# Hough votes in three chunks of ten angles, back-projection over boxes of met pixels, tiles brought by GpSimd's DMA queue

### Which function is being tuned?

```python
# x: (8, 128, 32, 32); vote: (1024 pixels, 89 rho rows * 30 angles), a 0/1 matrix, one rho row per pixel and angle
y     = conv1x1(x, W_to, b_to)                                  # 128 -> 32 channels
total = maximum(vote.sum(axis=0), 1.0)
ht    = einsum('bcp,pq->bcq', relu(y), vote) / total            # Hough transform
z     = conv over rho only, 9 taps, 32 -> 32 channels (ht) + b_filt
z     = relu(batchnorm(z))                                      # statistics over all 8 images
iht   = einsum('bcq,pq->bcp', relu(z), vote) / 32               # back-projection
h2    = conv3x3(concat([y, iht]), W_cat) + b_cat
x     = batchnorm(x + conv1x1(h2, W_from, b_from))              # statistics over all 8 images
...                                                             # then a Haar block on the core's own image
```

### What was edited?

The same Hough columns are cut another way. The three chunks are ten neighbouring angles each, with all 48 rho rows; a pixel block's product runs from the first to the last row that it meets at those ten angles. Totals are made per chunk, by matmuls with 128 output partitions instead of 32, and the clamp to 1 and the reciprocal run on VectorE over the whole [128, 480] of a chunk; the division comes ahead of the spread. ScalarE then takes the high part straight from the spread's PSUM banks. The z statistics are read from PSUM. VectorE transposes z in 32x32 blocks where TensorE did before. The back-projection runs over 3 chunks x 4 windows of 12 rows x 2 image halves, each over the box of pixels met (two of the 24 are empty). The tiles come by three transfers of GpSimd's queue, issued once the last votes have landed, which write fp32r from fp32; VectorE's three roundings of tiles go. The pieces are 17 of 1024 columns instead of 15 of 1040, and all VectorE looks come behind the back-projection. Cut to its core:

```diff
-NCH = RB
+NCH = 3
+NA = NTH // NCH
+NWIN = 4
+WB = NBLK // NWIN
+CROWS = NROW * NA                       # 48 * 10 = 480
 # gpsimd
+pool.wait_ge(sem(f"votes_in{NCH - 1}_1"), 16)
+for c in range(NCH):
+    pool.dma_start(tiles[:, TCH[c]:TCH[c + 1]], ins["votet"][:, TCH[c]:TCH[c + 1]]) \
+        .then_inc(sem(f"tiles_in{c}"), 16)
 # tensor
-for t in range(RB):
-    hough(0, t)
-vote_totals()
-spread(0)
-warm_ones(WARM_SPREAD[0])
+for c in range(NCH):
+    hough(0, c, 0)
+    vote_totals(c)
+    hough(0, c, 1)
+warm_ones(WARM_SPREAD, RT_BANKS[1])      # 2 matmuls
+spread(0)                                # waits for ht_norm of all three chunks
 rho_conv(0)
 rho_conv(1)
 project_in(1, [(j, h) for h in range(2) for j in range(J)])
-rho_conv(2)
+rho_conv(2, terms=((0, 0), (1, 0)))
 transposes_r(1)
-rho_conv(3)
-for t in range(RB):
-    hough(1, t)
+rho_conv(2, terms=((0, 1),))
+for c in range(NCH):
+    hough(1, c, 0)
+    hough(1, c, 1)
+rho_conv(3)
 spread(1)
-transposes(0, 0) ... transposes(1, 2)    # 24 on TensorE
-for t in range(RB):
-    for r in range(NR):
-        product(0, t, r)
+for w in range(NWIN):
+    for r in range(NR):
+        product(0, w, r)                 # over BOXES[c][w][r]
 # vector, first group
+def total_of(c):
+    dve.wait_ge(sem("total_ps"), c + 1)
+    link(V.tensor_scalar(rtot[:, c, :], bank[TOTAL_BANKS[c]][:, 0:CROWS], 1.0, None, ALU.max))
+    link(V.reciprocal(rtot[:, c, :], rtot[:, c, :]))
+def ht_norm(g, c):
+    dve.wait_ge(sem("hough_ps"), NCH * g + c + 1)
+    ...
+    V.tensor_tensor(ht[:, :, CSEG * c:CSEG * c + CSEG].rearrange("p t (b a) -> p b t a", a=NA),
+                    by_row(bank[HOUGH_BANKS[c]][:, 0:CROWS]), by_row(rtot[:, c, :]), ALU.mult) \
+        .then_inc(sem("ht_norm"), 1)
-link(V.transpose(totalT[:, :], bank[TOTAL_BANK][:, 0:TOTCOLS]))
-link(V.tensor_scalar(tot_col[:, :], totalT[:, ::32], 1.0, None, ALU.max))
-link(V.reciprocal(tot_col[:, :], tot_col[:, :]))
-V.transpose(total[:, :], tot_col[:, :].unsqueeze(2).to_broadcast([128, TOTCOLS // 32, 32])) \
-    .then_inc(sem("total_ok"), 1)
+round_votes(*ROUND_DVE[1])
+total_of(0)
+round_votes(*ROUND_DVE[2])
+ht_norm(0, 0)
+for c in range(1, NCH):
+    total_of(c)
+    ht_norm(0, c)
 # vector, back-projection
-round_tiles(0)
+z_transpose(0)
+for m in range(G * NCH):
+    if m + 1 < G * NCH:
+        z_transpose(m + 1)
+    zT_lo(m)
```

More of the change, by code:

```diff
@@ L43, with pixel_rows @@
 NBLK = -(-(2 * REACH + 1) // RB)
-ROW1 = ROW0 + RB * NBLK
-SEG = NBLK * NTH
-NOUT = NBLK + 2
-ZSEG = NOUT * NTH
-NCH = RB
+NROW = RB * NBLK
+NCH = 3
+NA = NTH // NCH
+NWIN = 4
+WB = NBLK // NWIN
+CSEG = NBLK * NA
+SEG = NCH * CSEG
+NOUT = NBLK + 2
+CZ = NOUT * NA
+ZSEG = NCH * CZ
+CROWS = NROW * NA
+WQ = WB * NA
+assert WQ <= 32 and NWIN * WB == NBLK and NCH * NA == NTH
 BR, BC = 16, 8
 NR, NC = HH // BR, WW // BC
-def kept_blocks():
+def pixel_rows():
     angle = np.arange(NTH) * (np.pi / 2 / NTH)
@@ L56, in kept_blocks, with kept_rows @@
     rho = (j[:, :, None] - (WW - 1) / 2) * np.cos(angle) + ((HH - 1) / 2 - i[:, :, None]) * np.sin(angle)
-    row = np.round(rho).astype(int).reshape(NR, BR, NC, BC, NTH).transpose(0, 2, 1, 3, 4).reshape(KP, -1) + REACH
+    return np.round(rho).astype(int) + REACH
+def kept_rows():
+    row = pixel_rows().reshape(NR, BR, NC, BC, NCH, NA).transpose(4, 0, 2, 1, 3, 5).reshape(NCH, KP, -1)
     kept = []
-    for t in range(RB):
-        met = [r[r % RB == t] // RB for r in row]
+    for met in row:
@@ L61, in kept_blocks, with met_boxes @@
         span = [[int(m.min()), int(m.max()) + 1] for m in met]
         span[int(np.argmin([a for a, _ in span]))][0] = 0
-        span[int(np.argmax([b for _, b in span]))][1] = NBLK
+        span[int(np.argmax([b for _, b in span]))][1] = NROW
         kept.append(span)
     return kept
-KEPT = kept_blocks()
+def met_boxes():
+    window = pixel_rows().reshape(NR, BR, WW, NCH, NA) // (WB * RB)
+    boxes = []
+    for ch in range(NCH):
+        boxes.append([])
+        for w in range(NWIN):
+            boxes[-1].append([])
+            for r in range(NR):
+                met = (window[r, :, :, ch] == w).any(2)
+                ys, xs = np.where(met.any(1))[0], np.where(met.any(0))[0]
+                box = (int(ys[0]), int(ys[-1]) + 1, int(xs[0]) // 2 * 2, int(xs[-1]) // 2 * 2 + 2) if len(ys) else None
+                boxes[-1][-1].append(box)
+    return boxes
@@ L71 @@
+KEPT = kept_rows()
+BOXES = met_boxes()
 CHOFF, KOFF = [], []
 _o = 0
-for _t in range(RB):
+for _span in KEPT:
     CHOFF.append(_o)
     KOFF.append([])
-    for _a, _b in KEPT[_t]:
+    for _a, _b in _span:
         KOFF[-1].append(_o)
-        _o += (_b - _a) * NTH
+        _o += (_b - _a) * NA
 CHOFF.append(_o)
[L80 to L83, removed]
-BEYOND = B * (NRHO - RB * NOUT) * NTH / RB
-NWIN = 3
-WBLK = NBLK // NWIN
-WROWS = WBLK * NTH
@@ L91 @@
[L91 to L110, removed]
@@ L111 @@
-assert all(met_columns(*TILES[0], r) == (0, NC) for r in range(NR))
-TOTCOLS = -(-SEG // 32) * 32
-WARM_START, WARM_RT, WARM_SPREAD, WARM_V, WARM_NORM, WARM_L1 = 4, 1, (3, 2), 3, 11, (1, 1, 3, 2, 4)
+NVOTE = _o
+TOFF, TCH = [], []
+_o = 0
+for _ch in range(NCH):
+    TCH.append(_o)
+    TOFF.append([])
+    for _w in range(NWIN):
+        TOFF[-1].append([])
+        for _box in BOXES[_ch][_w]:
+            TOFF[-1][-1].append(_o)
+            if _box:
+                _o += (_box[1] - _box[0]) * (_box[3] - _box[2])
@@ new lines, with both_kept @@
+TCH.append(_o)
+NTILE = _o
+def both_kept():
+    hough = np.zeros((KP, 128, NRHO, NTH), bool)
+    back = np.zeros((HH, WW, NRHO, NTH), bool)
+    for ch in range(NCH):
+        a = slice(NA * ch, NA * ch + NA)
+        for k, (lo, hi) in enumerate(KEPT[ch]):
+            hough[k, :, ROW0 + lo:ROW0 + hi, a] = True
+        for w in range(NWIN):
+            rows = slice(ROW0 + RB * WB * w, ROW0 + RB * WB * (w + 1))
+            for r, box in enumerate(BOXES[ch][w]):
+                if box:
+                    back[BR * r + box[0]:BR * r + box[1], box[2]:box[3], rows, a] = True
+    back = back.reshape(NR, BR, NC, BC, NRHO, NTH).transpose(0, 2, 1, 3, 4, 5).reshape(KP, 128, NRHO, NTH)
+    return hough & back
@@ L191, in new @@
             return at(name, shape, dt, place(n))
[L194 to L202, removed]
+        r_raw = place(4 * NVOTE)
+        r_votes = place(4 * NVOTE)
+        r_tiles = place(4 * NTILE)
+        r_q = place(4 * 2 * B * ZSEG)
+        r_z = place(4 * B * NCH * 128)
+        r_ht = place(4 * RB * SEG)
+        r_rtot = place(4 * NCH * CROWS)
+        r_rest = base[0]
+        assert 4 * RB * SEG >= 2 * 4 * J * 128 and 4 * NCH * CROWS >= 4 * PIECE
+        r_sb = new("r_sb", [128, NPIX])
+        early = [new(f"early_piece{n}", [128, PIECE]) for n in range(EARLY)]
         X = new("X", [128, B, NPIX])
@@ L207, in hough_haar_program @@
         pad = new("pad", [128, G, HH + 2, WW + 2])
[L208 to L230, removed]
@@ L231, in hough_haar_program @@
-        h2 = at("h2", [128, J, 512], F32, r_ring)
-        devs = at("devs", [128, 2, NPIX], F32, r_raw)
+        pad_i = new("pad_i", [128, G, HH + 2, WW + 2])
+        raw = at("raw", [128, NVOTE], F32, r_raw)
+        ring = at("ring", [128, NVOTE], F32R, r_votes)
+        tiles = at("tiles", [128, NTILE], F32R, r_tiles)
+        ht4 = at("ht4", [128, 2, B, NCH, CZ], F32R, r_q)
+        zT = at("zT", [128, G, NCH, 2, NWIN, J, CW], F32R, r_q)
+        assert 4 * 2 * G * NCH * NWIN * J * CW <= 4 * 2 * B * ZSEG - 4 * 4 * C
@@ new lines, in hough_haar_program @@
+        z = at("z", [128, B, NCH, NWIN, 32], F32, r_z)
+        ht = at("ht", [128, RB, SEG], F32, r_ht)
+        zt = at("zt", [128, 2, J, NWIN, CW], F32, r_ht)
+        rtot = at("rtot", [128, NCH, CROWS], F32, r_rtot)
+        pieces = [*early]
+        pieces += [at(f"piece_raw{n}", [128, PIECE], F32, r_raw + 4 * PIECE * n) for n in range(RAW_SLOTS)]
+        pieces += [at("piece_r_sb", [128, PIECE], F32, r_rest)]
+        pieces += [at(f"piece_votes{n}", [128, PIECE], F32, r_votes + 4 * PIECE * n) for n in range(VOTE_SLOTS)]
@@ L234, in hough_haar_program @@
+        pieces += [at("piece_rtot", [128, PIECE], F32, r_rtot)]
+        pieces += [at(f"piece_z{n}", [128, PIECE], F32, r_z + 4 * PIECE * n) for n in range(Z_SLOTS)]
+        assert len(pieces) == max(SLOTS) + 1 and VOTE_SLOTS * PIECE <= NVOTE and Z_SLOTS * PIECE <= B * NCH * 128
+        h2 = at("h2", [128, J, 512], F32, r_tiles)
+        devs = at("devs", [128, 2, NPIX], F32, r_tiles + 4 * J * 512)
+        assert 4 * J * 512 + 4 * 2 * NPIX <= 4 * NTILE
         wto = new("wto", [128, CW])
@@ L251, in hough_haar_program @@
         vsq = new("vsq", [128, B])
-        rest = new("rest", [128, NCH + NLOOK])
-        inexact = new("inexact", [128, NCH + NLOOK + 1])
+        rest = new("rest", [128, NLOOK])
+        inexact = new("inexact", [128, NLOOK + 1])
         bn1 = new("bn1", [128, 4])
@@ L267, in later @@
             return t
[L270 to L294, removed]
```

(197 more changed lines are left out.)

416 lines of the change are left out of this document (180 added, 236 removed).

### What did one profiled run look like?

How to read it: one execution, slowest core, us unless ns; L and a number is a source line. 1 busy time by engine, 2 the same in 40 slices (tenths; PEclk the granted TensorE clock), 3 DMA queues, 4 the chain that set the end, 5 groups by cost and what they waited for, 6 DMA issues and landing times.

```text
span 130.9 us, 2813 instructions; the slowest of 8 cores (129.0 to 130.9 us)
## 1 busy us (share of the span) xinstructions
PE 112.8 (86%) x1177; PEld 78.0 (60%) x1177; DVE 64.4 (49%) x146; ACT 55.1 (42%) x101; POOL 18.4 (14%) x47
## 2 busy tenths in 40 slices
PE   7858998988999979989999999999987888897700
PEld 4312398748499949834488868866733235684500
DVE  0015596497653156758994600050017997422480
ACT  0040357606462124456993330082013998642500
POOL 7400000000000000000000000001029200391391
PEclk9999999999999999999999999999999999999995
DMA  6599999999999999999999994000000000000004
GB/s 25 179 304 310 296 313 297 340 327 210 227 205 216 381 349 203 200 214 218 320 378 282 286 319 160 5 0 5 5 0 0 5 0 0 0 0 0 5 8 165
DMA packets 6485, 22.12 MB, mean 169 GB/s; under 512 B 1109, under 2 KB 1501, under 8 KB 6109
## 3 DMA queue, kind: packets, MB, share of 16 engines
q1 hardware_dynamic: 6325, 21.77, 58.8%
q10 hardware_dynamic: 144, 0.13, 0.3%
HBM read 21.37 MB, written 0.52 MB: 167 GB/s over the span
## 4 chain that ended last, share of the span: by engine, by line
PE 55%; DMA 11%; DVE 9%; issue 7%; ACT 6%; SPq 6%; POOL 3%; POOLq 1%; DVEq 0%
PE psum L684 14%; PE psum L608 13%; DMA raw<-votec 11%; PE psum L597 7%; PE psum L555 7%; SPq L407 4%; ACT devs L983 3%; PE psum L529 3%; PE psum L670 2%; PE psum L754 2%; PE psum L520 1%; PE psum L769 1%; SPq L411 1%; DVE zst L1138 1%; POOL lifted L373 1%
## 5 line engine op out<-in xcount | busy, mean ns | idle before, releaser
L555 PE MATMUL psum<-ring,rT 128*128 128x180 f32 (+4 forms) x128 | 15.8, 279 | 0.8 <-ACT ring L848 0.7
L555 PEld LDWEIGHTS psum<-ring,rT 128*128 128x128 f32 x128 | 15.0, 191 | 1.5 <-issue 1.2
L597 PE MATMUL psum<-ht,w_rho_r 128*128 128x360 f32 (+1 forms) x72 | 13.1, 334 | 0.8 <-ACT ht L848 0.7
L597 PEld LDWEIGHTS psum<-ht,w_rho_r 128*128 128x128 f32 x72 | 11.9, 188 | 2.4 <-issue 1.9
L529 PE MATMUL psum<-rT 128*128 128x512 f32 x37 | 11.5, 426 | 1.5 <-DVE X L1268 1.3
L492 POOL PARTITION_ALL_REDUCE inexact<-rest x1 | 0.6, 563 | 84.6 <-ACT image_piece L880 84.6
L684 PE MATMUL psum<-tiles_later,zT 120*128 120x512 f32 (+2 forms) x64 | 11.6, 336 | 0.0
L608 PE MATMUL psum<-pad,w 32*32 32x512 f32 x288 | 10.7, 599 | 0.1
L520 PE MATMUL psum<-X,wto 128*32 128x512 f32 x32 | 8.5, 597 | 2.6 <-DMA X<-x 2.6
L684 PEld LDWEIGHTS psum<-tiles_later,zT 120*128 120x128 f32 x64 | 9.8, 189 | 1.4
L983 ACT ACTIVATE devs<-X,small 128x1024 f32<-128x1024 f32 x8 | 9.2, 1153 | 2.3 <-DVE small L1273 2.3
(11 more groups left out here) (166 smaller groups left out, 152.4 us busy)
## 6 DMA issues: line engine op xcount, KB each, us to landing
image_piece<-rest SPq DMA_DIRECT2D x9, 520.0 KB, 14.0
X<-x SPq DMA_DIRECT2D x8, 512.0 KB, 12.8
back_piece<-rest SPq DMA_DIRECT2D x4, 520.0 KB, 12.3
tiles_first_in<-votet SPq DMA_DIRECT2D x1, 1920.0 KB, 18.7
raw<-votec SPq DMA_DIRECT2D x4, 360.0 KB, 11.5
tiles_later_in<-votet SPq DMA_DIRECT2D x1, 1320.0 KB, 13.5
tiles_later_in<-votet SPq DMA_DIRECT2D x1, 1200.0 KB, 18.6
raw_piece<-rest SPq DMA_DIRECT2D x2, 520.0 KB, 15.2
```

The source lines that it names most:

```text
L555: mm = nc.tensor.matmul(bank[HOUGH_BANKS[g][t]][:, a * NTH:b * NTH], rT[:, l, k, g, :], votes_of(ring, t, k), start=(k == 0 and l == 0), s ...
L597: mm = nc.tensor.matmul(o[:, c0:c0 + n], w_rho_r[:, wl, s, :], ht4[:, hl, b, ZSEG - n:ZSEG], start=first, stop=(s == 2 and hl == 1))
```

### What were the times without the change?

| | before |
|---|---|
| measured, median of 3 | 134.05 us |
| the profiled execution: its own time | 132.71 us |
| its span, slowest core | 130.9 us |
| busy: TensorE matmuls / VectorE / ScalarE / GpSimd | 112.8 / 64.4 / 55.1 / 18.4 us |
| moved by DMA | 22.12 MB, mean 169 GB/s |
| granted TensorE clock, mean by core | 0.975 to 0.991 |

### What was expected?

The prediction took TensorE to set the pace nearly everywhere. Its terms were 134.05 - 8.9 - 1.8 - 1.2 + 4.2 + 1 = 127.4 us, given as 127.5 us, range 122 to 132.5.

### Did it help?

Faster: a run takes 3.4% less time than it did.

The changed kernel takes 129.77 us (median of 10 runs, 129.27 to 130.6) against 134.57 us for the kernel before, measured beside it (median of 10; 134.45 us without the one of 142.43 us). The ratio is 0.966, with a 95% interval of 0.963 to 0.970: 3.4% faster. The profiled execution took 129.45 us, with a span of 127.6 us on its slowest core.

The account below looks back on a forecast made before the run.

Parts of the forecast that it names:

- the forecast gains: TensorE savings: 8.9 us in the back-projection with its transposes, 1.8 us in the second Hough product, 1.2 us hidden.
- the forecast losses: Time added at the first rho convolution: 4.2 us of later start and 1 us for a lower granted clock.
- Back-projection: TensorE's back-projection matmuls: 88 of 285 columns take 13.9 us instead of 19.5 us, saving 5.6 us.
- Transposes of z moved to VectorE: Ahead of back-projection matmuls: TensorE is rid of 24 transposes of 0.136 us each, saving 3.3 us.
- Second Hough product: Second image group's Hough product on TensorE: 48 matmuls instead of 64, saving 1.8 us.
- Division ahead of the spread: Around the rho convolutions: dividing before the spread and rho_conv(3) behind the Hough product together hide about 1.2 us.
- Reciprocals: VectorE, before the spread: three of 3.2 us each; rho convolution starts near 34 us instead of 29.83, 4.2 us lost.
- The clock: TensorE, idle about 7 us before the rho convolution, may come back at a lower granted clock: 1 us lost.
- Tiles by GpSimd's queue: Tile transfers for the back-projection: they have until about 63 us and should be there.
- The feared slow queue: GpSimd's tile transfers at 60 GB/s: 3.2 MB lands near 76 us, back-projection waits, kernel takes about 137 us.
- X's second half: Transfer of X's second half: delayed by the tiles, but wanted only near 37 us.

### Why was the prediction right, and where its sizes were off?

The kernel went from 134.57 to 129.77 us. The main cause: TensorE was the limit in the back-projection, and its work there shrank. From the start of the back-projection to its end it took 21.50 us before and 12.89 us after. Of the 8.6 us, 5.95 are the back-projection's own matmuls, 1.58 are transposes of z that left TensorE (eight more, 1.02 us, stood ahead of it), and 1.08 are matmuls of the 3x3 convolution that only moved ahead of it. Against this, three reciprocals over 128x480 on VectorE made the first rho convolution start 4.6 us later than in the kernel before, and behind the idle time its first two steps took 2.5 us longer at a lowered clock.

The forecast was 127.5 us, range 122 to 132.5. The measured time lies inside, and the gains and losses came where they were forecast. Read from the two traces, the forecast gains were nearly right (11.9 us forecast, 11.3 found) and the forecast losses too small (5.2 us forecast, 8.3 found); 0.3 us more was gained behind the back-projection. The traces give 3.3 us less in all, the medians 4.8 us, the forecast had 6.6.

- **Back-projection, forecast 5.6 us saved.** It measured 5.95 us from start to start. There are 84 matmuls and not 88, as three of the 24 boxes are empty and not two, with 290 columns on average. Right in mechanism and nearly in size: with wider boxes, 5840 more columns in the same number of matmuls, the stage grew by 1.73 us and the time by 2.0 us.
- **Transposes of z moved to VectorE, forecast 3.3 us saved.** In the trace of the kernel before they take 1.02, 0.79 and 0.79 us from their start to the next work, 2.6 us. With 24 transposes put back on TensorE the stage grew by 2.5 us and the time by 2.6 us. The term was over-sized by 0.7 us, since it took a merged line's length, latency included, for the cost of eight.
- **Second Hough product, forecast 1.8 us.** 64 matmuls in 7.32 us became 48 in 5.59 us: 1.7 us.
- **Division ahead of the spread (the small matmuls that lay the Hough result out for the rho convolution) and the last rho convolution behind the Hough product, forecast 1.2 us.** From the first rho convolution's start to that of the second group of images it was 19.05 us and is 18.82 us, although the first two convolutions there lost 2.5 us to the clock and the Hough product gave 1.7 us; that leaves 1.0 us, a remainder that no run took by itself.
- **Reciprocals, forecast 3.2 us each and 4.2 us lost ahead of the rho convolution.** 3.15 us each, 4.6 us lost. With the reciprocals alone left out, the rho convolution started at 25.1 instead of 34.4 us, 4.7 us earlier than in the kernel before, and the kernel took 121.2 us, 7.8 us less than the changed kernel. The Trainium skill, in "VectorE: DVE Perf Modes", section "First, the fixed hardware budget", says that the reciprocal is made by an iterated divide with a repeat count of 8. That suggests a dearer operation for each element than a simple one; the trace agrees in kind, with 3.15 us for 480 columns where the clamp over the same columns takes 0.66 us.
- **The clock, forecast 1 us.** This is the step that was mis-sized. TensorE idled 6.1 us, the granted clock then was 0.50 (1.2 GHz), and the spread with the first two rho convolutions took 7.7 us. With TensorE filled until the spread they took 4.6 us at full clock, 3.1 us less, and the kernel took 125.56 us, 3.4 us less than the changed kernel beside it: the lowered clock costs over three times what was set for it. About 0.6 us of it fall on the spread, inside the 4.6 us above.
- **Two small losses not foreseen.** The rho convolutions of the second group take 7.15 us from first to last, where they took 6.21 us. ScalarE makes each next high part behind its copy of z, and that copy now waits for VectorE's statistics, so TensorE stops twice between them, for 0.16 and 0.26 us, and has to start anew. And in the statistics behind them TensorE idles 0.85 us where it idled 0.49, while VectorE's small steps there take longer (below). Both causes are read from the traces; no run tried them.
- **Tiles by GpSimd's queue, forecast to be there in time.** The three transfers were issued from 21.3 us on and landed 10.4 to 17.9 us later, the last at 40.9 us; TensorE never waited for them, and wanted the first near 70 us. With the tiles brought by SyncE's queue and rounded by VectorE the kernel took 130.0 us, against 128.99 us. The feared slow queue did not come about.
- **X's second half, forecast to be delayed by the tiles but not wanted before 37 us.** Right in both: without GpSimd's transfers it landed some 2 to 4 us earlier, and in the changed kernel TensorE, which wanted it at 40.1 us, did not wait. It came no later than in the kernel before. With the reciprocals left out it was wanted at 28.3 us, and TensorE waited 2.34 us on the slowest core and under 1 us on the others: the next limit behind the reciprocals.

What stays open: the 1.5 us between the 4.8 us of the medians and the 3.3 us of the two traces, and whether a cheaper form of the reciprocals gives back all that leaving them out gave.

### What carries over to other kernels?

Size an operation by how its own rows grow with the element count, not by its neighbours: two reciprocals of 1 and 12 columns in the old trace gave 6.4 ns a column and foretold 3.2 us where the new one took 3.15. Look for a narrow form of the data before making reciprocals: the kernel before made them on 12 columns in 0.23 us, 1.7 us with the transposes on both sides (26.92 to 28.58 us). No run tried that in the new layout. When a new wait opens ahead of TensorE, add to it what follows at half the clock, and ask whether idle TensorE can be filled up to the time at which the wait ends and no further: here 15 filler calls gave 3.4 us, and 26, which ended 4.1 us too late, cost 1.9 us.

### What did the runs show of the hardware?

Small VectorE operations grew slower while GpSimd worked. In the kernel before, three steps of the statistics ran while GpSimd was idle:

```profile
57.15 0.23 DVE L1216 TENSOR_SCALAR zd<-zst,small 128x18 f32<-128x18 f32 x1
57.41 0.18 DVE L1217 TENSOR_TENSOR zdw<-zd,zw 128x18 f32<-128x18 f32 x1
57.63 0.18 DVE L1218 CUSTOM_DVE_ANT_0 zdw<-zd,zdw 128x18 f32<-128x18 f32 x1
```

In the changed kernel GpSimd combines the fusion weights and scales another table at the same time (its timeline, then VectorE's):

```profile
62.39 1.71 POOL L503 TENSOR_TENSOR fus<-fus_t 128x128 f32<-128x128 f32 x4
64.06 1.50 POOL L506 TENSOR_SCALAR sa<-sa 128x512 f32<-128x512 f32 x1
```

```profile
63.35 0.36 DVE L1189 TENSOR_SCALAR zd<-zst,small 128x18 f32<-128x18 f32 x1
63.75 0.39 DVE L1190 TENSOR_TENSOR zdw<-zd,zw 128x18 f32<-128x18 f32 x1
64.17 0.54 DVE L1191 CUSTOM_DVE_ANT_0 zdw<-zd,zdw 128x18 f32<-128x18 f32 x1
```

The three take 1.29 us instead of 0.59. The Trainium skill, in "GPSIMD Engine Reference", section "1. Specifications", says that GpSimd shares its SBUF interfaces with VectorE, with contention when VectorE's instruction is in a 2-port mode or has two SBUF inputs. The rows agree for the last two, from 0.18 us each to 0.39 and 0.54 us; the first, with one operand of 128x18 and one of 128x1, grew too, from 0.23 to 0.36 us. No run here took GpSimd's work away by itself. The chain on VectorE is 0.7 us longer, and TensorE's convolution steps cover it only in part: TensorE idles 0.85 us where it idled 0.49.

The other surprise is the price of columns in fp32r. Between boxes of 290 and of 360 columns on average a column costs 0.30 ns (1.73 us for 5840), less than the 0.42 ns that the forecasts took for a column at 2.4 GHz, while the average matmul of the changed back-projection takes 153 ns (12.89 us for 84). The start times in the changed kernel's trace show that the price is uneven. From one matmul's start to the next it is 234 ns on average for 512 columns and 120 ns for 256, so 0.45 ns for each column between them, but 130 ns for 96 columns, and 174 ns for 288, as much as the 175 ns for 352. Some of the smaller boxes thus cost more than their columns; why, no run here shows.
